# Attention with the order of VectorE's instructions changed within a round

## The chip, the cores and the metric

The kernel runs on all 8 cores of one Trainium2 chip, each core on its own part of the tokens, with no exchange between them. The time is that of the slowest core, in microseconds on the device. Three runs of the kernel before took 537.0, 537.98 and 538.1 us, median 537.98.

## What is computed

One pre-norm layer over `x` of 2 batches, 4096 tokens and 256 channels, in float32: local attention with a window of five tokens, then a product-key expert layer with 16384 experts. Cut to what matters:

```python
x = x + attn(layernorm(x))     # scores over tokens s-2 .. s+2, softmax, values
x = x + ffn(layernorm(x))

def ffn(inputs):               # batch norm over all tokens first
    q = (batchnorm(inputs) @ w_q.T) ...
    sim = q . keys_p                        # 8 heads, 2 x 64 keys
    indices, sc = top 8 of the 8 x 8 sums of the two top 8
    hmid = sigmoid(sc) * gelu(inputs . down[indices])
    return sum(hmid * up[indices])
```

The batch norm needs mean and variance of every channel over all tokens. Each core computes the attention of all tokens for these sums, and keeps only its own rows.

## The kernel before

It has an attention stage, which fills the first 240 us or so, and an expert stage behind it. The change touches the attention stage alone.

**Rounds.** The sequence is cut into 34 windows of 128 rows (124 of them new), for both batches at once (`NB` = 2). The rounds are software-pipelined: in round `i` every engine works on several windows. Every engine runs `attention(half, par)` with `i = 2 * half + par`, in the order of its own program; semaphores alone tie them together. The first five windows are the core's own (`OWN`), and their rows are stored to scratch in DRAM.

**VectorE in round `i`** (lines 1145 to 1246) does, in this order:

- `row_roots` (L1103 to 1124): seven steps of a reciprocal square root on a 128x4 tile, of which each reads what the one before wrote, so that each waits for its own signal (`root_step`). Between two steps one entry of the list `fill` is issued: the reciprocal of the softmax sums of window `i-2` (L1151), its two outputs (`output`, L1160: probabilities times values, scaled, plus residual), the statistics of the x rows of window `i+3` (`xa_stats`, L1175) and of the residual rows of window `i-2` (`x2_stats`, L1168).
- `nbias` (L1192), and the factor `rstd` times the tokens' counted mark (L1198), then the wait for that factor and the normalized rows `ln2` of window `i-3` (L1204, one instruction for each batch). GpSimd (L622) and ScalarE (L970) add these and their squares to the batch-norm sums.
- the rows' low part (L1216): transposed rows of window `i+1` in PSUM minus their rounded high part. It waits for ScalarE's copies (`lnT_ready`), and TensorE's next product (L734) waits for it (`lnT_split`).
- the mask (L1224, one for each batch), which waits for the scores (L764, `s_done`) and the values (`v_ready`).
- four aggregations of the statistics (L1239), the negated maximum of the masked scores (L1243, `nmax`), for which ScalarE's Exp waits, and `veps` (L1246), which the next round's first root step (L1114) reads.

**ScalarE in round `i`** (L936 to 979): the product's copy (L941), high part (L946) and fp32 copy (L947, `lnT_ready`) of the transposed rows of window `i+1`, values (L952), transposed probabilities (L956), normalized x rows of window `i+2` (L963), squares (L970), two Exps (L974), and in some rounds the rounding of one piece of an expert table (L984). Which rounds these are is `down_at`: two of three from round 3 on, until 16 pieces are done.

```python
        def down_at(i):
            three, k = divmod(i - DOWN_AT, 3)
            return 2 * three + k if k < 2 else -1
```

**TensorE in round `i`**: L734, the transposes L707, L749, L755, in rounds 22 to 25 a fold of the keys (L698), the scores L764, the output product L774. **GpSimd**: bias onto the residual rows (L600), the two additions to the sums (L622, L624), in table rounds the low part of the piece (L628). **SP**'s queue: in round `i` it waits for `x2_ready` (the outputs of window `i-2`), loads the x rows of window `i+4` (L447), then stores the core's own rows (L452, L457) and moves table pieces (L481, L477, L487). The x buffers are a ring of six, and so the outputs of window `i-2` release that load.

Of the kernel before, what the change touches and what calls it, by code (L numbers as in the profile page):

```python
# [19 lines left out]
def window_attention_peer_kernel(  # L20
# [33 lines left out]
    OWN = -(-S // QS)  # L54
# [24 lines left out]
    with ctx:  # L79
# [284 lines left out]
        def wait(eng, s, value):  # L364

            if value > 0:
                eng.wait_ge(s, value)
# [730 lines left out]
        def _(dve):  # L1098
# [46 lines left out]
            def attention(half, par):  # L1145
                i = 2 * half + par
                fill = []

                def reciprocal():
                    wait(dve, p_ready, i - 1)  # L1150
                    v.reciprocal(rcp[:, :], rsum[par][:, :]).then_inc(rcp_ready, 1)  # L1151

                def output(b):
                    if b == 0:
                        wait(dve, rcp_ready, i - 1)
                        wait(dve, o_done, i - 1)
                        wait(dve, xb_ready, i - 1)
                        wait(dve, x2_out[par], 16 * stored(i - 4))
                        wait(dve, ln2_ready, i - 3)
                    ins = v.scalar_tensor_tensor(x2[par][:, b, :], ps_o[:, b, :], rcp[:, b:b + 1],  # L1160
                                                 x_sb[(i - 2) % RING][:, b, :], ALU.mult, ALU.add)
                    if b == NB - 1:
                        ins.then_inc(x2_ready, 1)

                def x2_stats(b):
                    if b == 0:
                        wait(dve, x2_ready, i - 1)
                    ins = v.bn_stats(bst[:, NB + b, :], x2[par][:, b, :])  # L1168
                    if b == NB - 1:
                        ins.then_inc(x2_seen, 1)  # L1170

                def xa_stats(b):
                    if b == 0:
                        wait(dve, x_in[(i + 3) % RING], 16 * ((i + 3) // RING + 1))
                    ins = v.bn_stats(bst[:, b, :], x_sb[(i + 3) % RING][:, b, :])  # L1175
                    if b == NB - 1:
                        ins.then_inc(xa_seen, 1)
                if is_step(i - 2):
                    fill += [reciprocal, lambda: output(0), lambda: output(1)]
                if is_step(i + 3):  # L1180
                    fill += [lambda: xa_stats(0), lambda: xa_stats(1)]
                if is_step(i - 2):
                    fill += [lambda: x2_stats(0), lambda: x2_stats(1)]
                if i == STEPS + 1:
                    fill += [lambda: group_low(0)]
                if i == STEPS + 2:
                    fill += last_sums(STEPS - 2, 0)
                if is_step(i + 2) or is_step(i - 3):
                    wait(dve, veps_ready, i + 3)
                    wait(dve, ln_ready, min(i, STEPS - 2) + 1 if i >= 0 else 0)  # L1190
                    row_roots(rstd[par][:, :], rstd_p, ROOT * (i + 2), fill)
                    v.scalar_tensor_tensor(nbias[par][:, :], rstd_p[:, 0:NB], -1.0, mv[:, 0:NB, 0],  # L1192
                                           ALU.mult, ALU.mult).then_inc(norm_set, 1)
                    n = i - 3
                    if is_step(n):
                        if n == 0:
                            dve.wait_ge(late_in, 16 * 4)
                        v.tensor_scalar(rstd[par][:, NB:2 * NB], rstd_p[:, NB:2 * NB], counted_sb[:, n:n + 1], None,  # L1198
                                        ALU.mult).then_inc(counted_ready, 1)
                        dve.wait_ge(counted_ready, n + 1)  # L1200
                        wait(dve, ln2_out[1 - par], 16 * stored(n - 2))
                        wait(dve, stats_added, 2 * min(n - 1, STEPS - 2))
                        for b in range(NB):
                            last = v.tensor_scalar(ln2[1 - par][:, b, :], x2[1 - par][:, b, :], mv[:, NB + b, 0:1],  # L1204
                                                   rstd[par][:, NB + b:NB + b + 1], ALU.subtract, ALU.mult)
                        last.then_inc(ln2_ready, 1)
                else:
                    for f in fill:
                        f()
                if i == 0:  # L1210
                    mask_constant()
                if is_step(i + 1):
                    if i == -1:
                        split_products()
                    wait(dve, lnT_ready, i + 2)
                    v.tensor_tensor(lnT_lo[1 - par], ps_t, lnT_hi[1 - par], ALU.subtract).then_inc(lnT_split, 1)  # L1216
                    if i == -1:
                        split_values()
                if is_step(i):
                    mask = blocked_sb[:, 0, :] if i == 0 else blocked_sb[:, 1, :] if i == OWN - 1 else band[:, :]  # L1220
                    wait(dve, s_done, i + 1)
                    wait(dve, v_ready, i + 1)
                    for b in range(NB):
                        last = v.scalar_tensor_tensor(sm[:, b, :], ps_s[:, b, :], vu[par][:, b, H:H + 1],  # L1224
                                                      mask, ALU.add, ALU.add)
                    last.then_inc(masked, 1)
                ahead, behind = is_step(i + 3), is_step(i - 2)
                if ahead or behind:
                    if is_step(i + 2) or is_step(i - 3):
                        wait(dve, norm_set, i + 3)  # L1230
                    if is_step(i - 3):
                        wait(dve, ln2_ready, i - 2)
                    if ahead:
                        wait(dve, xa_seen, i + 4)
                    if behind:
                        wait(dve, x2_seen, i - 1)
                    dve.nop(nofuse=True)
                    for b in range(0 if ahead else NB, 2 * NB if behind else NB):
                        last = v.bn_aggr(mv[:, b, :], bst[:, b, :])  # L1239
                    last.then_inc(mv_ready, 1)  # L1240
                if is_step(i):
                    wait(dve, masked, i + 1)
                    v.tensor_reduce(nmax[:, :], sm, AX.X, ALU.max, negate=True).then_inc(nmax_ready, 1)  # L1243
                if ahead or behind:
                    wait(dve, mv_ready, i + 4)
                    v.tensor_scalar(veps, mv[:, :, 1], EPS, None, ALU.add).then_inc(veps_ready, 1)  # L1246

            def split_products():

# [264 lines left out]
```

## Time and profile before

| | |
|---|---|
| median of three runs | 537.98 us (537.0 to 538.1) |
| the profiled execution | 539.21 us |
| its span on the slowest core | 537.4 us |
| spans of the eight cores | 531.2 to 537.4 us |
| TensorE matmul busy | 482.8 us (90%) |
| VectorE busy | 456.0 us (85%) |
| ScalarE busy | 295.0 us (55%) |
| GpSimd busy | 235.6 us (44%) |

The trace is that of one profiled execution on the slowest core. All its times are counted from the start of the span. Busy time is an average over two stages with different limits, so the attention stage has to be read by itself, in order of time. An instruction's row gives its start and its length; on VectorE the next one may start before the length is over. Behind "idle before" stands how long the engine stood and what released it. PE is TensorE, DVE VectorE, ACT ScalarE, POOL GpSimd, SPq the DMA queue of SP. `flat`, `bank`, `both` and `room` are buffers that many tiles share, so one name stands for several tiles, and the line tells which is meant.

### The profile page before, as it was taken

How to read it: one execution, taken by the hardware profiler on the slowest of the kernel's cores; microseconds unless marked ns; L12 is line 12 of the kernel's file. 1: busy time of each engine (PE TensorE's matmuls, PEld its weight loads, DVE VectorE, ACT ScalarE, POOL GpSimd, SP SyncE). 2: the span in 40 equal slices, each digit the busy share in tenths (PEclk: the TensorE clock that was granted, in tenths of full speed). 3: DMA queues.
4: the chain of work that ended last, by engine and by line, in shares of the span. 5: the costliest groups of instructions: out<-in, count | busy, mean ns of one | idle time of the engine just before them, and what ended most of it. 6: DMA issues, size and time to landing. Idle time of an engine off the chain costs nothing.

```text
span 537.4 us, 14812 instructions; the slowest of 8 cores (531.2 to 537.4 us)
## 1 busy us (share of the span) xinstructions
PE 482.8 (90%) x5240; PEld 440.0 (82%) x5240; DVE 456.0 (85%) x1984; ACT 295.0 (55%) x728; POOL 235.6 (44%) x200
## 2 busy tenths in 40 slices
PE   3899889999999999878949798899989999975997
PEld 2799878998899998877848778889879898975887
DVE  2579799999998899973898987979869899799973
ACT  2389889899898888653532334233333334332222
POOL 1304767787776776737510132324314344233100
PEclk9999999999999999969989999899999999999999
DMA  5214655766534222008742664657746589687000
GB/s 144 73 44 114 199 160 176 215 179 195 178 99 139 80 91 87 1 4 272 239 153 72 206 190 145 187 178 220 221 156 204 186 247 302 194 252 241 16 13 11
DMA packets 53658, 81.73 MB, mean 152 GB/s; under 512 B 6096, under 2 KB 22480, under 8 KB 53584
## 3 DMA queue, kind: packets, MB, share of 16 engines
q1 hardware_dynamic: 53040, 80.26, 48.0%
q8 instruction: 42, 0.69, 0.5%
q10 hardware_dynamic: 544, 0.52, 0.3%
q14 instruction: 32, 0.26, 0.2%
HBM read 69.23 MB, written 11.53 MB: 150 GB/s over the span
## 4 chain that ended last, share of the span: by engine, by line
PE 32%; DVE 18%; issue 3%; ACT 1%; DMA 1%; POOL 0%; DVEq 0%; SPq 0%; ACTq 0%
PE bank L848 13%; PE bank L866 9%; PE bank L812 5%; PE both L879 4%; DVE topi L1314 3%; DVE grid L1412 3%; DVE cols_gate L1394 2%; DVE top L1308 1%; DVE room L1353 1%; DVE rows_hot L1383 1%; DMA down_lo<-down_lo_scratch 1%; DVE cols_hot L1383 1%; DVE room L1359 1%; DVE room L1351 1%; DVE besti L1338 1%
## 5 line engine op out<-in xcount | busy, mean ns | idle before, releaser
L649 POOL TENSOR_TENSOR wgt_lo<-grid,wgt_hi 128x512 fp32r<-128x512 f32 x48 | 64.9, 1351 | 130.3 <-DVE cols_gate L1394 93.3
L1036 ACT ACTIVATE wgt_hi<-grid 128x512 fp32r<-128x512 f32 x64 | 40.5, 632 | 78.1 <-PE bank L848 70.3
L1018 ACT ACTIVATE grid<-bank 128x512 f32<-128x512 f32 x64 | 38.3, 599 | 80.2 <-PE bank L866 80.2
L866 PE MATMUL bank<-ln_hi,down_hi 128*128 128x256 f32 x256 | 78.8, 308 | 0.9 <-DMA down_lo<-down_lo_scratch 0.9
L848 PE MATMUL bank<-up_hi,wgt_hi 128*128 128x256 f32 x256 | 78.4, 306 | 0.7 <-DVE xres L1372 0.6
L866 PE MATMUL bank<-ln_lo,down_hi 128*128 128x256 f32 x256 | 74.6, 291 | 0.0
L866 PE MATMUL bank<-ln_hi,down_lo 128*128 128x256 f32 x256 | 74.4, 290 | 0.0
L848 PE MATMUL bank<-up_hi,wgt_lo 128*128 128x256 f32 x256 | 72.9, 285 | 0.0
L734 PE MATMUL bank<-ln_hi,wgt_lo 128*128 128x256 f32 x272 | 59.4, 303 | 5.0 <-DVE ln_lo L1216 3.2
L879 PEld LDWEIGHTS both<-cols_gate,rows_hot 64*128 64x128 f16 x2048 | 31.0, 94 | 32.8 <-issue 27.4
L879 PE MATMUL both<-cols_gate,rows_hot 64*128 64x32 f16 x2048 | 36.8, 174 | 23.4 <-DVE grid L1412 22.7
L622 POOL TENSOR_TENSOR room<-room,flat 128x512 f32<-128x512 f32 x31 | 39.7, 1279 | 41.3 <-DVE flat L1204 41.3
L749 PE MATMUL bank<-wgt_hi,ln_hi 128*128 128x258 f32 x272 | 54.2, 297 | 0.9 <-DVE flat L1264 0.9
L848 PE MATMUL bank<-up_lo,wgt_hi 128*128 128x256 f32 x192 | 54.7, 285 | 0.0
L866 PEld LDWEIGHTS bank<-ln_hi,down_hi 128*128 128x128 f32 x256 | 51.3, 200 | 2.9 <-issue 1.4
L734 PEld LDWEIGHTS bank<-ln_hi,wgt_lo 128*128 128x128 f32 x272 | 45.0, 193 | 10.0 <-DVE ln_lo L1216 9.5
L866 PEld LDWEIGHTS bank<-ln_lo,down_hi 128*128 128x128 f32 x256 | 51.3, 200 | 1.4 <-issue 1.4
L848 PEld LDWEIGHTS bank<-up_hi,wgt_hi 128*128 128x128 f32 x256 | 48.9, 191 | 2.9 <-DVE wgt_lo L1402 1.5
L866 PEld LDWEIGHTS bank<-ln_hi,down_lo 128*128 128x128 f32 x256 | 51.2, 200 | 0.0
L1412 DVE TENSOR_TENSOR grid<-grid,both 128x512 f32<-128x512 f32 x64 | 43.4, 678 | 9.1 <-PE both L879 8.9
L848 PEld LDWEIGHTS bank<-up_hi,wgt_lo 128*128 128x128 f32 x256 | 49.2, 192 | 0.0
L600 POOL TENSOR_TENSOR flat<-flat 128x512 f32<-128x512 f32 x34 | 43.7, 1286 | 10.0 <-ACT flat L963 9.9
(156 smaller groups left out, 1384.1 us busy)
## 6 DMA issues: line engine op xcount, KB each, us to landing
up_lo<-up_lo_scratch SPq DMA_DIRECT2D x96, 256.0 KB, 3.7
down_lo<-down_lo_scratch SPq DMA_DIRECT2D x64, 256.0 KB, 4.1
flat<-x_tiles SPq DMA_DIRECT2D x34, 256.0 KB, 2.8
grid<-down_t SPq DMA_DIRECT2D x16, 256.0 KB, 4.6
down_lo_scratch<-down_lo SPq DMA_DIRECT2D x16, 256.0 KB, 3.5
grid<-up_c SPq DMA_DIRECT2D x16, 256.0 KB, 4.5
up_lo_scratch<-up_lo SPq DMA_DIRECT2D x16, 256.0 KB, 4.5
down_hi<-up_lo_scratch SPq DMA_DIRECT2D x16, 256.0 KB, 4.4
```

What stands on the lines that cost most here:

```text
L600: g.tensor_tensor(xb, xb, bv_sb[:, :].unsqueeze(1).broadcast_to([P, NB, H]), ALU.add).then_inc(xb_ready, 1)
L622: g.tensor_tensor(acc_mid[:, 0, :], acc_mid[:, 0, :], l2, ALU.add).then_inc(stats_added, 1)
L649: g.tensor_tensor(wgt_lo[m % 2][:, :, :].rearrange("p x (b t) -> p x b t", b=TS), of_unit(m), wgt_hi[m % 2].rearrange("p x (b t) -> p x b ...
L734: last = mm(ps_g[:, m, :], w, x_, start=(t_ == 0), stop=(t_ == len(terms) - 1))
L749: last = mm(ps_v[b], x_, w, start=(t_ == 0), stop=(t_ == len(terms) - 1))
L812: last = mm(ps_sim[m][:, :], lnbT[:, c, n % 2 * P:(n % 2 + 1) * P], fold[:, c, m * 512:(m + 1) * 512], start=(c == 0), stop=(c == HC - 1))
L848: last = mm(ps_y[:, t % 2, :], w[:, x, :], t_, start=(b == 0 and x == 0 and k == 0), stop=(b == TS - 1 and x == 2 * CS - 1 and k == 2))
L866: last = mm(ps_hid[s_ % 2][:, c * GT:(c + 1) * GT], w, x_, start=(m == 0), stop=(m == len(terms) - 1))
L879: last = mm(ps_gate[:, t % 2, j, :], rows_hot[s_ % 2][side, j // 2, :, j % 2], cols_gate[s_ % 2][side, m, j // 2, :, j % 2], start=(m == 0 ...
L1018: a(grid[d // ST % 2][:, :, d % ST, :, :].rearrange("p b c t -> p c b t"), ps_hid[d % 2][:, :].rearrange("p (c b t) -> p c b t", c=CS, b=S ...
L1036: a(wgt_hi[m % 2].rearrange("p x (b t) -> p x b t", b=TS), of_unit(m), ACT.Copy).then_inc(wgt_rounded, 1)
L1412: v.tensor_tensor(block_, block_, ps_gate[:, :, :, :].rearrange("p h j n -> p n j h"), ALU.mult).then_inc(gated, 1)
```

## The change

It reorders VectorE's attention rounds and nothing else.

- The rows' low part of window `i+1` (`split_rows`) is issued between the counted factor and its reader, where the round has both; otherwise it stays where it was.
- The two masks become `mask_scores(0)` and `mask_scores(1)`, each with its own increment of `masked`. The second is issued behind the aggregations, then `veps`, and the maximum last. It waits for `masked` to reach `2 * (i + 1)`.
- In the list `fill` the first x statistic moves from behind the two outputs to between the reciprocal and the first output.

```diff
--- before.py
+++ after.py
@@ -1146,6 +1146,18 @@
                 i = 2 * half + par
                 fill = []
 
+                def split_rows():
+                    wait(dve, lnT_ready, i + 2)
+                    v.tensor_tensor(lnT_lo[1 - par], ps_t, lnT_hi[1 - par], ALU.subtract).then_inc(lnT_split, 1)
+
+                def mask_scores(b):
+                    mask = blocked_sb[:, 0, :] if i == 0 else blocked_sb[:, 1, :] if i == OWN - 1 else band[:, :]
+                    if b == 0:
+                        wait(dve, s_done, i + 1)
+                        wait(dve, v_ready, i + 1)
+                    v.scalar_tensor_tensor(sm[:, b, :], ps_s[:, b, :], vu[par][:, b, H:H + 1],
+                                           mask, ALU.add, ALU.add).then_inc(masked, 1)
+
                 def reciprocal():
                     wait(dve, p_ready, i - 1)
                     v.reciprocal(rcp[:, :], rsum[par][:, :]).then_inc(rcp_ready, 1)
@@ -1176,9 +1188,13 @@
                     if b == NB - 1:
                         ins.then_inc(xa_seen, 1)
                 if is_step(i - 2):
-                    fill += [reciprocal, lambda: output(0), lambda: output(1)]
+                    fill += [reciprocal]
                 if is_step(i + 3):
-                    fill += [lambda: xa_stats(0), lambda: xa_stats(1)]
+                    fill += [lambda: xa_stats(0)]
+                if is_step(i - 2):
+                    fill += [lambda: output(0), lambda: output(1)]
+                if is_step(i + 3):
+                    fill += [lambda: xa_stats(1)]
                 if is_step(i - 2):
                     fill += [lambda: x2_stats(0), lambda: x2_stats(1)]
                 if i == STEPS + 1:
@@ -1197,6 +1213,8 @@
                             dve.wait_ge(late_in, 16 * 4)
                         v.tensor_scalar(rstd[par][:, NB:2 * NB], rstd_p[:, NB:2 * NB], counted_sb[:, n:n + 1], None,
                                         ALU.mult).then_inc(counted_ready, 1)
+                        if is_step(i + 1):
+                            split_rows()
                         dve.wait_ge(counted_ready, n + 1)
                         wait(dve, ln2_out[1 - par], 16 * stored(n - 2))
                         wait(dve, stats_added, 2 * min(n - 1, STEPS - 2))
@@ -1212,18 +1230,12 @@
                 if is_step(i + 1):
                     if i == -1:
                         split_products()
-                    wait(dve, lnT_ready, i + 2)
-                    v.tensor_tensor(lnT_lo[1 - par], ps_t, lnT_hi[1 - par], ALU.subtract).then_inc(lnT_split, 1)
+                    if not is_step(i - 3):
+                        split_rows()
                     if i == -1:
                         split_values()
                 if is_step(i):
-                    mask = blocked_sb[:, 0, :] if i == 0 else blocked_sb[:, 1, :] if i == OWN - 1 else band[:, :]
-                    wait(dve, s_done, i + 1)
-                    wait(dve, v_ready, i + 1)
-                    for b in range(NB):
-                        last = v.scalar_tensor_tensor(sm[:, b, :], ps_s[:, b, :], vu[par][:, b, H:H + 1],
-                                                      mask, ALU.add, ALU.add)
-                    last.then_inc(masked, 1)
+                    mask_scores(0)
                 ahead, behind = is_step(i + 3), is_step(i - 2)
                 if ahead or behind:
                     if is_step(i + 2) or is_step(i - 3):
@@ -1239,11 +1251,13 @@
                         last = v.bn_aggr(mv[:, b, :], bst[:, b, :])
                     last.then_inc(mv_ready, 1)
                 if is_step(i):
-                    wait(dve, masked, i + 1)
-                    v.tensor_reduce(nmax[:, :], sm, AX.X, ALU.max, negate=True).then_inc(nmax_ready, 1)
+                    mask_scores(1)
                 if ahead or behind:
                     wait(dve, mv_ready, i + 4)
                     v.tensor_scalar(veps, mv[:, :, 1], EPS, None, ALU.add).then_inc(veps_ready, 1)
+                if is_step(i):
+                    wait(dve, masked, 2 * (i + 1))
+                    v.tensor_reduce(nmax[:, :], sm, AX.X, ALU.max, negate=True).then_inc(nmax_ready, 1)
 
             def split_products():
```

## Rows read from the trace of the kernel before

**Rows 1.** Spans and granted clocks, the slowest core.

```profile
core 7: 537.4 us, clock 0.977
```

**Rows 2.** Busy time (instructions) of each engine, PE clock, DMA share, GB/s, 76 to 153 us.

```profile
76.00:153.00 77.00, 74.06 (x558) 69.10 (x559) 75.60 (x374) 70.18 (x194) 62.28 (x50) 1.00 0.61 185
```

**Rows 3.** VectorE in order of time: start, length (us), line, operation, operands, count.

```profile
104.11 0.15 DVE L1192 SCALAR_TENSOR_TENSOR nbias<-bank,mv 128x2 f32<-128x2 f32 x1
104.17 0.21 DVE L1198 TENSOR_SCALAR rstd<-bank,counted_sb 128x2 f32<-128x2 f32 x1
104.42 0.73 DVE L1204 TENSOR_SCALAR flat<-flat,mv,rstd 128x256 f32<-128x256 f32 x2
105.07 0.68 DVE L1216 TENSOR_TENSOR ln_lo<-bank,ln_hi 128x512 fp32r<-128x512 f32 x1
105.67 0.60 DVE L1224 SCALAR_TENSOR_TENSOR flat<-bank,flat 128x128 f32<-128x128 f32 x2
106.19 0.37 DVE L1239 BATCH_NORM_AGGREGATE mv<-bst 128x2 f32<-128x6 f32 x4
106.47 0.39 DVE L1243 TENSOR_REDUCE nmax<-flat 128x2 f32<-128x256 f32 x1
106.78 0.15 DVE L1246 TENSOR_SCALAR bank<-mv 128x4 f32<-128x4 f32 x1
106.96 0.16 DVE L1114 TENSOR_SCALAR rstd<-bank 128x4 uint32<-128x4 uint32 x1
...
107.16 0.17 DVE L1116 SCALAR_TENSOR_TENSOR bank<-bank,rstd 128x4 f32<-128x4 f32 x1
107.37 0.48 DVE L1160 SCALAR_TENSOR_TENSOR flat<-both,rcp,flat 128x256 f32<-128x256 f32 x1
107.77 0.16 DVE L1117 TENSOR_TENSOR bank<-bank,rstd 128x4 f32<-128x4 f32 x1
...
108.30 0.42 DVE L1175 BATCH_NORM_STATS2 bst<-flat 128x6 f32<-128x256 f32 x1
108.63 0.15 DVE L1119 SCALAR_TENSOR_TENSOR bank<-bank,rstd 128x4 f32<-128x4 f32 x1
```

**Rows 4.** ScalarE in order of time, a step with a table piece, one without.

```profile
106.89 0.41 ACT L974 ACTIVATE flat<-flat,nmax 128x128 f32<-128x128 f32 x1 [0.35 <-DVE nmax L1243]
...
109.41 0.59 ACT L947 ACTIVATE flat<-bank 128x512 f32<-128x512 f32 x1
...
112.66 0.41 ACT L974 ACTIVATE flat<-flat,nmax 128x128 f32<-128x128 f32 x1 [0.35 <-DVE nmax L1243]
...
114.65 0.60 ACT L947 ACTIVATE flat<-bank 128x512 f32<-128x512 f32 x1
```

**Rows 5.** TensorE in order of time, the first output product of two rounds.

```profile
105.09 1.13 PE L774 MATMUL both<-flat 128*128 128x256 f32 x4 [0.43 <-ACT flat L956]
...
110.87 0.48 PE L774 MATMUL both<-flat 128*128 128x256 f32 x1 [0.26 <-ACT flat L956]
```

**Rows 6.** Waits, 40 to 76 us: us in total, times, longest.

```profile
DVE flat L1204 <- DVE rstd L1198: 1.7, 2, 0.9
...
DVE bst L1175 <- DMA flat<-x_tiles: 1.2, 1, 1.2
```

**Rows 7.** Waits, 80 to 220 us, VectorE on TensorE.

```profile
DVE flat L1224 <- PE bank L764: 4.0, 4, 1.2
```

**Rows 8.** DMA issues at 60 us and at 103 us: KB, us to landing.

```profile
flat<-x_tiles SPq DMA_DIRECT2D x1, 256.0 KB, 6.7
...
flat<-x_tiles SPq DMA_DIRECT2D x1, 256.0 KB, 2.8
```

**Rows 9.** GpSimd's last addition and VectorE's normalized rows, in order of time.

```profile
109.12 1.28 POOL L600 TENSOR_TENSOR flat<-flat 128x512 f32<-128x512 f32 x1
...
162.20 1.28 POOL L600 TENSOR_TENSOR flat<-flat 128x512 f32<-128x512 f32 x1
...
162.99 0.96 DVE L1204 TENSOR_SCALAR flat<-flat,mv,rstd 128x256 f32<-128x256 f32 x2
```

## The prediction

> **What bounds the kernel now.** I read first the spans of the cores: the slowest one, core 7, has 537.4 us [rows 1], and its profiled execution took 539.21 us, 1.23 us above the median of the three runs. Then busy time by stretch: between 76 and 153 us, deep in the attention stage, VectorE is busy 75.60 of 77 us with 374 instructions, and TensorE 74.06 [rows 2]. VectorE issues 28 instructions in a full round, so this is 13.4 rounds of 5.76 us. Then VectorE in order of time, from `nbias` of one round into the root steps of the next, with hardly a gap [rows 3]. What the reader is to see there is the distance from one start to the next. `nbias` takes 0.15 us but the next instruction starts 0.06 us after it; `veps` takes 0.15 too, but `L1114`, which reads it, starts 0.18 after it. So an instruction that depends on the one before pays the whole duration and a signal, and an independent one hides that. Then ScalarE in the same stretch [rows 4]: the first Exps of two rounds lie 5.77 us apart (106.89, 112.66). It idles 0.35 us ahead of each Exp shown, for the negated maximum, and the rest is packed. A step that also rounds a piece of the table needs 3.11 us from its first Exp (106.89) to the end of the fp32 copy of the rows (109.41 + 0.59); one that rounds none 2.59 (112.66 to 114.65 + 0.60). TensorE waits 0.26 to 0.43 us a round for the transposed probabilities [rows 5], so it has 5.34 to 5.51 us of work in a round. VectorE sets the pace, with two engines close behind.
>
> I number rounds by the window whose scores VectorE masks. Rounds 8 to 21 and 27 to 30 are regular; 6 and 7 wait for DMAs [rows 6], 22 to 25 for TensorE, which folds the keys there [rows 7]. By `down_at`, two rounds in three from 3 on, 16 in all, round a table piece after their Exps.
>
> **The change part by part.** The first edit, the rows' low part behind the counted factor: today the factor and its reader lie 0.25 us apart (104.17, 104.42). The split does not need the factor, so it may start 0.06 us after it (as `nbias` and factor) at best, 0.21 (the factor's duration) at worst; `ln2` then follows 0.60 later, by when the factor is long there. That frees 0.04 to 0.19 us; I take 0.17, as the nearest row is the 0.06. The same edit makes a new wait: the split now stands 0.65 us earlier, ahead of both `ln2` instructions, and needs ScalarE's copy of the rows; behind it in VectorE's order are `ln2`, the mask and the maximum, and for that maximum ScalarE's next Exp waits. `ln2` comes 0.4 us later in the round (0.60 less the 0.17). GpSimd's two additions wait for it, whose sums nobody needs before the stage ends, and ScalarE's squares, the last thing ahead of the Exps, where ScalarE idles 0.35 [rows 4]; what exceeds that would lengthen the round.
>
> The second edit, half of the mask behind the aggregations: from the first mask to `L1114` it is 1.29 us today (105.67 to 106.96). Afterwards: mask 0.26, four aggregations 0.28, second mask to the reduction 0.38 (0.34 of the mask and 0.04 of signal, with `veps` inside), the reduction to `L1114` 0.31, as from reduction to `veps` today; sum 1.23. It frees 0.06 us. But the maximum itself ends 1.31 us after the first mask instead of 1.19.
>
> The third edit, an x statistic between reciprocal and output: the output starts 0.21 us after `L1116`, where `nbias` and its successor need 0.06 [rows 3]. Whether the reciprocal's signal or the output's five waits make up the rest, 0.33 us of statistic (108.30 to 108.63) lies ahead of both. It frees 0 to 0.15 us; I take 0.13. It also puts the wait for the x load ahead of the outputs, and these 0.4 us later; behind them are SP's next x load and the store of the residual rows. Loads mostly land in 2.8 us [rows 8], so that costs nothing from round 8 on, as the last rival works out. Removed or added is no arithmetic, only one semaphore increment a round.
>
> VectorE alone: 5.77 − 0.17 − 0.06 − 0.13 = 5.41 us a round. Now the loop through ScalarE: Exp to end of the copy 3.11, signal 0.04, split 0.60, `ln2` 0.65, first mask to maximum 1.31, signal 0.03 (106.86 to 106.89): 5.74 us where the step before rounds a table piece, 5.22 where not. Today that loop has no `ln2` in it and a shorter tail, some 4.97, so it was hidden. Hence:
>
> - Nine of rounds 8 to 21 follow a table step: 5.77 to 5.74, together −0.3.
> - Rounds 9, 12, 15, 18, 21 and 27 follow none: 5.41, less a new collision. `ln2` starts today 0.21 us before GpSimd ends its last addition (109.12 + 1.28 against 110.19, one round after 104.42) and still takes 0.73. In a round 0.36 shorter they overlap 0.42, as GpSimd wins back some 0.15 of its own wait for the squares. In a folding round they overlapped 0.49 (162.20 + 1.28 against 162.99) and the two `ln2` took 0.96 [rows 9]. Between nothing at 0.21 and 0.23 at 0.49 I take 0.17 (bounds 0 and 0.3). That leaves 0.19 a round, −1.1.
> - Rounds 28 to 30 have neither table nor the fourth addition: 3 × 0.36, −1.1.
> - Rounds 31 and 32 load no x: 0.21 each, −0.4.
> - Rounds 6 and 7 wait on DMAs. In front of `ln2` VectorE stands 1.7 us in two waits there, of which the split can cover 0.6 each, but the outputs now stand behind the late x loads: +0.2 (bounds −1.2 and +2; near the middle, because an output's delay of 0.4 and the late maximum take most of the cover back).
> - Rounds 22 to 25: TensorE is the bound and stays so, 0. Rounds up to 5 and 26 change by some 0.1 each way and are left out. What lies behind the attention stage is untouched and moves up.
>
> Sum −2.7 us: the profiled execution 536.5, the median **535.3 us**.
>
> **The rivals.** *The collision is paid in full.* `ln2` waits until GpSimd's addition has ended, so 0.42 us in each of the six rounds take more than the 0.36 gained; these rounds stay at 5.77 and 1.1 us of the gain are lost: 536.4. For it: `ln2` is lengthened at all; against it: by less than half of an overlap of 0.49, and not at all at 0.21 [rows 9]. 0.08. The Trainium skill has this as a rule, in "SBUF — State Buffer", section "The single rule": such a `tensor_scalar` and a GpSimd addition share a port pair under an exclusive lock, and the later one is blocked until the other has finished. By that rule the trace agrees that the two collide, not that all of the overlap is paid.
>
> *The order is indifferent.* If VectorE empties between any two instructions, nothing can be hidden and the edits do nothing: 537.98. For it speaks that busy time already covers 98% of the stretch [rows 2]; against it the 0.06 and 0.18 us above [rows 3]. This is what the Trainium skill has in "VectorE: DVE Perf Modes", section "The DRAIN you can't avoid": no next instruction before the pipeline is empty, and a semaphore costs nothing extra. No change also comes out if TensorE needs its upper bound of 5.51, which with the collision's 0.3 leaves the six rounds nothing and rounds 28 to 30 0.26 each, and rounds 6 and 7 lose 1: −0.3 − 0.8 − 0.4 + 1 = −0.5, 537.5. Together 0.19.
>
> *ScalarE's copy is not late.* The loop of 5.74 is a sum of distances in packed queues; if its pieces follow faster once VectorE comes out of a wait, by 0.33 us together, the nine rounds fall to 5.41 too: −3.0 more, 532.3; without the collision 531.3. Against it stands that ScalarE's work from Exp to copy is gapless [rows 4] and VectorE's from split to maximum too [rows 3]. 0.13.
>
> *The x load becomes the pace (slower).* An output releases the next x load; the next round's statistic waits for it. Today 5.77 us lie between; the change takes away 1.34 (statistic 0.40, outputs 0.47 twice) and the round's 0.36, so 4.1 us are left. A landing of over 4.1 us then stops each round, which lasts landing + 1.34 + 0.1 us. At 60 us a load took 6.7 [rows 8], and the statistic stood 1.2 us for it. Were three rounds more to run at 6.5 us, each would take 7.9, together +6.4 − 2.7: 541.7; one such round decides nothing, from two on the change loses. Against it: the next loads behind that stretch land in 2.8. 0.11.
>
> **How the numbers follow.** The forecast has 0.49. Faster: it, the collision and the copy that is not late, 0.70; the same (within 0.2%, 1.1 us, about what a measurement of this kernel can tell from no change): the indifferent order, 0.19; slower: the x load, 0.11. The forecast's own range, by the bounds of the split (0.04), the collision and rounds 6 and 7, is 533.9 to 536.8. The stated range takes in the middle of the fast rival, 532.0, and the lower part of no change, up to 537.6; left out are the rest of these and the slow rival, about 2 in 10.
>
> **What would show it.** Right: in rounds after a table step VectorE idles some 0.2 to 0.4 us ahead of the split, released by ScalarE's copy, and the round is 5.74; in rounds 28 to 30 it is 5.41 with no such wait; output follows `L1117` by 0.07, split the factor by 0.06, `L1114` the reduction by 0.31; `ln2` lengthens to about 0.9 in rounds 12, 15, 18 and 21. Wrong: 5.41 also after table steps, 5.77 everywhere, or x loads ahead of the statistics past 75 us.

## The result, and the profile after

In runs side by side the kernel before took 538.1 us (median) and the changed one 535.4; the ratio of their times is 0.9944, with a 95% interval of 0.9926 to 0.9962. It is faster, by 0.56%. The forecast was 535.3 us, in a range of 532.0 to 537.6. In some executions some of the cores show a lower granted clock and a longer span; the ratios leave these out, and rows are read from a core at its usual clock.

The profiled execution of the changed kernel took 535.6 us. Its slowest core is core 3; core 7 is the one that was slowest before [rows 1]:

```profile
core 3: 533.8 us, clock 0.965
...
core 7: 532.2 us, clock 0.965
```

In the kernel before the cores reach round 2 up to 4.4 us apart, so stages are compared on all eight. I take the start of `L1114` as a round's mark on each core, and the median over the eight cores (us):

| | round 2 to 5 | 5 to 9 | 9 to 21 | 21 to 26 | 26 to 31 | 31 to 36 | 2 to 36 |
|---|---|---|---|---|---|---|---|
| before | 17.30 | 26.89 | 69.29 | 33.74 | 29.07 | 24.46 | 200.77 |
| the change | 17.14 | 27.15 | 68.18 | 33.70 | 27.62 | 24.64 | 198.41 |

The attention stage gives 2.4 us. It comes from rounds 9 to 21 (1.1) and 26 to 30 (1.45); the other stretches gain and lose at most 0.3 us each. VectorE of core 3 in order of time, two rounds (`L1151` is the split, `L1158` the mask, `L1222` the normalized rows, `L1260` the maximum, `L1257` `veps`, `L1187` the x statistics, `L1172` the outputs):

```profile
100.45 0.21 DVE L1214 TENSOR_SCALAR rstd<-bank,counted_sb 128x2 f32<-128x2 f32 x1
100.86 0.69 DVE L1151 TENSOR_TENSOR ln_lo<-bank,ln_hi 128x512 fp32r<-128x512 f32 x1 [0.20 <-ACT flat L947]
101.47 0.72 DVE L1222 TENSOR_SCALAR flat<-flat,mv,rstd 128x256 f32<-128x256 f32 x2
102.11 0.34 DVE L1158 SCALAR_TENSOR_TENSOR flat<-bank,flat 128x128 f32<-128x128 f32 x1
102.38 0.37 DVE L1251 BATCH_NORM_AGGREGATE mv<-bst 128x2 f32<-128x6 f32 x4
102.66 0.32 DVE L1158 SCALAR_TENSOR_TENSOR flat<-bank,flat 128x128 f32<-128x128 f32 x1
102.90 0.15 DVE L1257 TENSOR_SCALAR bank<-mv 128x4 f32<-128x4 f32 x1
103.01 0.42 DVE L1260 TENSOR_REDUCE nmax<-flat 128x2 f32<-128x256 f32 x1
103.35 0.15 DVE L1114 TENSOR_SCALAR rstd<-bank 128x4 uint32<-128x4 uint32 x1
...
103.53 0.17 DVE L1116 SCALAR_TENSOR_TENSOR bank<-bank,rstd 128x4 f32<-128x4 f32 x1
103.61 0.42 DVE L1187 BATCH_NORM_STATS2 bst<-flat 128x6 f32<-128x256 f32 x1
103.95 0.15 DVE L1117 TENSOR_TENSOR bank<-bank,rstd 128x4 f32<-128x4 f32 x1
104.01 0.47 DVE L1172 SCALAR_TENSOR_TENSOR flat<-both,rcp,flat 128x256 f32<-128x256 f32 x1
...
109.08 0.15 DVE L1114 TENSOR_SCALAR rstd<-bank 128x4 uint32<-128x4 uint32 x1
...
111.91 0.21 DVE L1214 TENSOR_SCALAR rstd<-bank,counted_sb 128x2 f32<-128x2 f32 x1
112.04 0.68 DVE L1151 TENSOR_TENSOR ln_lo<-bank,ln_hi 128x512 fp32r<-128x512 f32 x1
112.64 0.88 DVE L1222 TENSOR_SCALAR flat<-flat,mv,rstd 128x256 f32<-128x256 f32 x2
...
114.67 0.15 DVE L1114 TENSOR_SCALAR rstd<-bank 128x4 uint32<-128x4 uint32 x1
```

From the bottom of the first round: `L1114` follows the reduction by 0.34 us where it followed `veps` by 0.18 [rows 3]; the first mask to `L1114` takes 1.24 us (102.11 to 103.35) where it took 1.29. The statistic stands 0.08 behind `L1116`, the output 0.06 behind `L1117`, where the output stood 0.21 behind `L1116`. In the round that follows no table step (mark 109.08) the split starts 0.13 us after the factor and nothing waits. In the first round shown the split waits 0.20 us for ScalarE's copy of the rows: mark 97.62 to 103.35 and 103.35 to 109.08 are 5.73 us, 109.08 to 114.67 is 5.59. What the reader is to see in that last round is the length of `L1222`: 0.88 us, not 0.72. GpSimd's addition of the same stretch:

```profile
111.77 1.27 POOL L600 TENSOR_TENSOR flat<-flat 128x512 f32<-128x512 f32 x1
```

It ends at 113.04, and `ln2` started at 112.64: they overlap 0.40. The waits of the changed kernel from 80 to 220 us (total, times, longest):

```profile
DVE flat L1158 <- PE bank L764: 5.8, 5, 1.6
...
DVE ln_lo L1151 <- ACT flat L947: 2.6, 13, 0.2
```

Thirteen rounds now have a wait ahead of the split, of 0.2 us each: twelve behind a table step, and round 32. VectorE waits for the scores in round 33 too, besides the four rounds of before [rows 7]; in the kernel before that wait was 0.21 us and lay behind 220 us. TensorE's scores and VectorE there:

```profile
207.20 1.06 PE L764 MATMUL bank<-flat 128*128 128x128 f32 x8
...
212.66 1.06 PE L764 MATMUL bank<-flat 128*128 128x128 f32 x8
...
218.11 1.06 PE L764 MATMUL bank<-flat 128*128 128x128 f32 x8
```

```profile
219.20 0.35 DVE L1158 SCALAR_TENSOR_TENSOR flat<-bank,flat 128x128 f32<-128x128 f32 x1 [0.62 <-PE bank L764]
```

The scores start 5.46 and 5.45 us apart. TensorE goes from product to product without an idle time in these rows: it has become the bound here, and the mask of round 33 waits 0.62 us for it.

### The profile page after: what moved, and what is told of

It reads as the page before. It is cut to its first block, busy times and chain, and to the rows that moved or that the text cites. A ratio compares the mean times of both kernels' runs of the same rounds, so it can differ in the third digit from the quotient of the medians.

```text
span 533.8 us, 14812 instructions; the slowest of 8 cores (527.7 to 533.8 us)
## 1 busy us (share of the span) xinstructions
PE 478.3 (90%) x5240; PEld 437.7 (82%) x5240; DVE 450.7 (84%) x1984; ACT 295.0 (55%) x728; POOL 235.4 (44%) x200
## 4 chain that ended last, share of the span: by engine, by line
PE 33%; DVE 17%; issue 3%; ACT 2%; DMA 1%; POOL 0%; DVEq 0%; SPq 0%; ACTq 0%
PE bank L848 13%; PE bank L866 11%; PE bank L812 5%; PE both L879 4%; DVE grid L1426 3%; DVE topi L1328 2%; DVE cols_gate L1408 2%; DVE room L1367 1%; DMA down_lo<-down_lo_scratch 1%; DVE top L1322 1%; DVE rows_hot L1397 1%; DVE room L1373 1%; DVE cols_hot L1397 1%; DVE room L1365 1%; DVE wgt_lo L1416 1%
```

## The experiments

The marks are again those of `L1114`, medians over the cores in us. The three versions with GpSimd's bias cut short are not in the table, as they leave out work. For two others no ratio is on record.

| | 5 to 9 | 9 to 21 | 26 to 31 | 2 to 36 | ratio of times |
|---|---|---|---|---|---|
| before | 26.89 | 69.29 | 29.07 | 200.77 | 1 |
| the change | 27.15 | 68.18 | 27.62 | 198.41 | 0.9944 (0.9926 to 0.9962) |
| third edit alone (x statistic) | 27.84 | 68.53 | 28.53 | 200.07 | 0.9968 (0.9946 to 0.9991) |
| first edit alone (split) | 26.23 | 67.73 | 28.23 | 197.28 | 0.9920 (0.9900 to 0.9940) |
| second edit alone (mask) | 26.80 | 69.55 | 28.80 | 200.47 | 0.9997 (0.9984 to 1.0010) |
| second and third, no first | 27.93 | 68.82 | 28.31 | 200.27 | 1.0002 (0.9965 to 1.0039) |
| first, and third from round 9 on | 26.18 | 67.17 | 27.72 | 196.26 | 0.9904 (0.9881 to 0.9927) |
| the change, rounding behind the copies | 27.11 | 67.58 | 27.53 | 198.15 | none |
| the change, rounding behind the probabilities | 27.34 | 66.49 | 27.80 | 196.61 | 0.9919 (0.9897 to 0.9942) |
| the same, third edit from round 9 on | 26.12 | 66.45 | 27.80 | 195.55 | 0.9913 (0.9891 to 0.9936) |
| the change, third edit from round 9 on | 26.27 | 68.21 | 27.62 | 197.77 | none |

**The edits one by one.** The third alone, split and masks as before:

```diff
-                    fill += [reciprocal, lambda: output(0), lambda: output(1)]
+                    fill += [reciprocal]
...
+                    fill += [lambda: xa_stats(0)]
...
+                    fill += [lambda: output(0), lambda: output(1)]
...
+                    fill += [lambda: xa_stats(1)]
```

> The third edit alone: one x statistic between the reciprocal and the first output, split and masks as before. Theory (an independent instruction hides what a dependent one pays): the stretch from L1114 to the counted factor falls from 2.98 to 2.83 us as in the changed kernel, the split does not wait, all 18 regular rounds (8 to 21, 27 to 30) take 5.62 us instead of 5.77, together -2.7 us, ratio about 0.995. Rival, order is indifferent: rounds stay at 5.77, ratio 1.000. Rival, x loads become the pace: statistics wait for x loads past 75 us and the time rises.

From `L1114` to the factor it is 2.83 us and most rounds take 5.64. But every third or so takes 5.83 to 5.88, as `ln2` meets GpSimd's addition there, and rounds 5 to 8 lose 0.95 us, so the stage gains 0.7 us and not 2.7. The waits of core 1 from 40 to 80 us:

```profile
DVE bst L1187 <- DMA flat<-x_tiles: 4.4, 2, 2.6
```

The same wait totals 1.2 us in the kernel before, on core 7 [rows 6]; in rounds 5 to 8 it takes 3.8 to 4.4 us on the eight cores, and 0.8 to 1.5 before. The order is not indifferent, and the x loads do hold up the rounds, but only where they land late.

The first alone:

```diff
                 if is_step(n):
...
+                        if is_step(i + 1):
+                            split_rows()
                         dve.wait_ge(counted_ready, n + 1)
...
+                    if not is_step(i - 3):
+                        split_rows()
```

> The first edit alone: the split between the counted factor and the normalized rows. Theory: VectorE alone would need 5.77 - 0.12 = 5.65; the loop Exp to copy 3.11, signal 0.04, split 0.60, normalized rows 0.65, mask to maximum 1.19, signal 0.03 is 5.62, so it stays just hidden: 5.65 in all 18 regular rounds, no wait ahead of the split above 0.05 us, -2.2 us, ratio 0.996. Rival (the split always has to wait, it is the moved split that costs): rounds after a table step stay at 5.74 and the split waits 0.1 to 0.2 us.

As expected: 5.65 in every regular round, with no wait ahead of the split.

```profile
98.48 0.16 DVE L1114 TENSOR_SCALAR rstd<-bank 128x4 uint32<-128x4 uint32 x1
...
101.46 0.21 DVE L1210 TENSOR_SCALAR rstd<-bank,counted_sb 128x2 f32<-128x2 f32 x1
101.59 0.68 DVE L1151 TENSOR_TENSOR ln_lo<-bank,ln_hi 128x512 fp32r<-128x512 f32 x1
...
104.12 0.16 DVE L1114 TENSOR_SCALAR rstd<-bank 128x4 uint32<-128x4 uint32 x1
...
109.77 0.16 DVE L1114 TENSOR_SCALAR rstd<-bank 128x4 uint32<-128x4 uint32 x1
```

The marks lie 5.64 and 5.65 apart, and the split follows the factor by 0.13. This edit alone moves the stage by 3.5 us, more than all three together and more than the 2.2 expected: rounds 5 to 8 give 0.66 us and round 26 0.34 that the theory had left out.

The second alone:

```diff
                 if is_step(i):
-                    mask_scores(0), mask_scores(1), aggregations, maximum, veps
+                    mask_scores(0), aggregations, mask_scores(1), veps, maximum
```

(The diff names the calls; their code is that of the change.)

> The second edit alone: one mask behind the aggregations, the maximum last. Theory: first mask to L1114 falls from 1.29 to 1.23 us, regular rounds take 5.71, -1.1 us, ratio 0.998; the Exps come 0.12 us later in the round and ScalarE's 0.35 us of idle time hides that. Rival: the later maximum is paid by ScalarE's chain, rounds stay at 5.77 or lengthen, ratio 1.000.

Uncollided rounds take 5.70 or 5.71, as the theory has it; but every third or so takes 5.91 to 5.95, with `ln2` at 0.95 us. Rounds 9 to 21 lose 0.26 us and rounds 26 to 30 gain 0.27. The rival's ratio is right, by the collision, which neither theory named here.

The second and the third without the first (the diff is against the change):

```diff
-                        if is_step(i + 1):
-                            split_rows()
                         dve.wait_ge(counted_ready, n + 1)
...
-                    if not is_step(i - 3):
-                        split_rows()
+                    split_rows()
```

> The change without its first edit: x statistic and mask moved, the split behind the normalized rows as before. Theory: without the split ahead of the normalized rows the loop through ScalarE is 3.11 + 0.04 + 0.60 + 1.31 + 0.03 = 5.09 us and hidden again, so all 18 regular rounds take 5.77 - 0.15 - 0.06 = 5.56 with no wait ahead of the split, after table steps too, and the normalized rows collide less with GpSimd. -3.8 us, ratio 0.993, faster than the whole change, whose rounds after a table step take 5.73. Rival (the wait is VectorE's cost wherever the split stands, or TensorE is the bound there): rounds after table steps stay at 5.73 and the ratio is above that of the change, 0.9944.

The theory was wrong by far. Rounds of 5.56 are there, without a wait, but every third one takes 6.05 to 6.14. The ratio is above that of the change, as the rival had it, but no round stays at 5.73. GpSimd and VectorE at such a round:

```profile
87.40 1.29 POOL L624 TENSOR_TENSOR room<-room,flat 128x512 f32<-128x512 f32 x1 [0.44 <-ACT flat L970]
...
89.92 1.28 POOL L600 TENSOR_TENSOR flat<-flat 128x512 f32<-128x512 f32 x1
```

```profile
90.44 1.24 DVE L1220 TENSOR_SCALAR flat<-flat,mv,rstd 128x256 f32<-128x256 f32 x2
```

`ln2` (here `L1220`) starts 0.76 us before GpSimd's addition ends (91.20) and takes 1.24 us, 0.51 more than 0.73. The other row says why the addition is late: GpSimd stood 0.44 us for ScalarE's squares. With the split behind `ln2`, `ln2` comes so early in the round that its squares are not ready when GpSimd wants them, and the chain of four additions slips towards the next `ln2`. On the slowest core of each run GpSimd waits up to 0.52 us for the squares in rounds 9 to 20 here, up to 0.31 with the second or the third edit alone, and 0.1 before; in the change and with the first edit alone it never waits for them there. So the first edit does not only hide a signal; it also moves `ln2` out of GpSimd's way.

**The wait ahead of the split.** The rounding of the table piece goes behind ScalarE's copies of the rows (this diff and those below are against the change):

```diff
                     a(lnT[1 - par], ps_t, ACT.Copy).then_inc(lnT_ready, 1)
+                n = down_at(i - 1)
+                if 0 <= n < ST:
+                    round_table(down_hi, n, down_staged)
...
-                n = down_at(i)
-                if 0 <= n < ST:
-                    round_table(down_hi, n, down_staged)
```

> The whole change, and ScalarE rounds its table piece behind the copies of the rows instead of behind the Exps. Theory (in rounds after a table step the split waits because the 0.52 us of rounding lie ahead of the copy): no wait ahead of the split, all regular rounds with a fourth GpSimd addition 5.58 (5.43 and 0.15 of collision) where the change has 5.73, rounds 28 to 30 stay at 5.43. -1.4 us against the change, ratio to the kernel before 0.992. Rival (VectorE's copy wait comes from TensorE's transposes, not from the rounding): the split still waits 0.2 us and rounds after table steps stay at 5.73.

Neither theory nor rival: some rounds fell to 5.44, but others take 5.74 to 5.80 where 5.58 had been expected, and the split still waited in seven of the thirteen rounds 9 to 21. To take the collision out of the picture, GpSimd's value bias was cut to 8 channels, first in the change, then in this version.

```diff
-                    g.tensor_tensor(xb, xb, bv_sb[:, :].unsqueeze(1).broadcast_to([P, NB, H]),
+                    g.tensor_tensor(xb[:, :, 0:8], xb[:, :, 0:8], bv_sb[:, 0:8].unsqueeze(1).broadcast_to([P, NB, 8]),
                                     ALU.add).then_inc(xb_ready, 1)
```

> The whole change, but GpSimd adds the value bias to 8 of 256 channels only (the other channels of the residual rows lack it), so that its last addition of a round is short. Theory (collision): rounds 9, 12, 15, 18, 21 and 27 fall from 5.58 to 5.43 and the normalized rows take 0.73 in all of them; rounds after a table step stay at 5.73, as these wait for ScalarE. Rival (5.58 is TensorE's or ScalarE's bound in these rounds): they stay at 5.58.

VectorE on core 4, in order of time:

```profile
102.59 0.15 DVE L1114 TENSOR_SCALAR rstd<-bank 128x4 uint32<-128x4 uint32 x1
...
105.83 0.69 DVE L1151 TENSOR_TENSOR ln_lo<-bank,ln_hi 128x512 fp32r<-128x512 f32 x1 [0.20 <-ACT flat L947]
...
108.32 0.15 DVE L1114 TENSOR_SCALAR rstd<-bank 128x4 uint32<-128x4 uint32 x1
...
111.88 0.72 DVE L1222 TENSOR_SCALAR flat<-flat,mv,rstd 128x256 f32<-128x256 f32 x2
...
113.76 0.15 DVE L1114 TENSOR_SCALAR rstd<-bank 128x4 uint32<-128x4 uint32 x1
```

A round after a table step keeps its 0.20 of wait and its 5.73 us; the next one, 5.59 in the change, takes 5.44, with `ln2` at 0.72. `ln2` takes 0.73 in every one of rounds 9 to 21, and some 0.88 in five of them in the change. The 0.15 was the collision.

> Both at once: the whole change, ScalarE's rounding behind the copies, and GpSimd's value bias on 8 of 256 channels only. Theory: neither wait nor collision is left, all regular rounds take VectorE's 5.43 us, or what TensorE needs if that is more: rounds 31 to 33 of the change took 5.45 there. Rival (a third limit, such as ScalarE's 5.42 us of work in a table step plus its waits): rounds after table steps above 5.5.

Rounds of 5.75 to 5.80 are left, so there is a further limit. ScalarE and TensorE of core 0 (`L984` is the rounding, `L959` the transposed probabilities, `L941` the copy of the next product):

```profile
104.72 0.84 ACT L941 ACTIVATE flat<-bank,c_sb 128x256 f32<-128x256 f32 x2 [0.35 <-PE bank L734]
...
106.40 0.65 ACT L984 ACTIVATE down_hi<-grid 128x512 fp32r<-128x512 f32 x1
...
107.44 0.42 ACT L959 ACTIVATE flat<-both 128x256 f32<-128x256 f32 x1
...
110.48 0.84 ACT L941 ACTIVATE flat<-bank,c_sb 128x256 f32<-128x256 f32 x2 [0.36 <-PE bank L734]
```

```profile
107.92 1.13 PE L774 MATMUL both<-flat 128*128 128x256 f32 x4 [0.24 <-ACT flat L959]
108.70 0.47 PE L734 MATMUL bank<-ln_hi,wgt_lo 128*128 128x256 f32 x1
```

It is a loop of its own: probabilities end at 107.86, the output product starts 0.06 later, the next product 0.78 after that, and ScalarE's copy of it at 110.48, after 0.36 us of waiting; from the start of one such copy to that of the probabilities there are 2.72 us, with the rounding in between. From `L941` to `L941` it is 5.76. The rounding had been moved out of one loop into another. A place outside of both is between the probabilities and the normalized x rows:

```diff
                     copy_fold(i - FOLD_AT)
+                n = down_at(i - 1)
+                if 0 <= n < ST:
+                    round_table(down_hi, n, down_staged)
                 if is_step(i + 2):
                     wait(act, norm_set, i + 3)
...
-                n = down_at(i)
-                if 0 <= n < ST:
-                    round_table(down_hi, n, down_staged)
```

> The whole change, and ScalarE rounds its table piece between the transposed probabilities and the normalized x rows: behind the copies of the rows and behind what TensorE's output product waits for. Theory: neither the loop Exp, copy, split, maximum nor the loop probabilities, output product, next product, copy holds the rounding any more (5.22 and 5.24 us), so the split never waits; what is left is the collision in rounds that follow four GpSimd additions. Rounds 9, 11, 12, 14, 15, 17, 18 and 20 take 5.58, rounds 10, 13, 16 and 19 5.43; from L1114 of round 9 to that of round 21 66.4 us, where the change has 68.2. Rival (ScalarE's 5.42 us of work in a table step is itself the limit, with some wait in each): table rounds at 5.6 to 5.8 and 68 us.

This came out as expected, 66.5 us from round 9 to round 21 in the median. VectorE's first root steps and normalized rows in order of time:

```profile
105.55 0.15 DVE L1114 TENSOR_SCALAR rstd<-bank 128x4 uint32<-128x4 uint32 x1
...
109.11 0.87 DVE L1222 TENSOR_SCALAR flat<-flat,mv,rstd 128x256 f32<-128x256 f32 x2
...
111.14 0.16 DVE L1114 TENSOR_SCALAR rstd<-bank 128x4 uint32<-128x4 uint32 x1
...
114.69 0.86 DVE L1222 TENSOR_SCALAR flat<-flat,mv,rstd 128x256 f32<-128x256 f32 x2
...
116.71 0.15 DVE L1114 TENSOR_SCALAR rstd<-bank 128x4 uint32<-128x4 uint32 x1
```

The marks lie 5.59 and 5.57 apart where `ln2` takes 0.87 or 0.86, and no split waits in the stretch. With the short bias as well:

> The same, with GpSimd's value bias on 8 of 256 channels only. Theory: wait, TensorE loop and collision are all gone: 5.43 to 5.46 us in all regular rounds, VectorE's own length or TensorE's work, and 65.3 us from round 9 to round 21. Rival (a further limit): rounds stay at 5.5 or above.

The first root steps of four rounds:

```profile
108.57 0.15 DVE L1114 TENSOR_SCALAR rstd<-bank 128x4 uint32<-128x4 uint32 x1
...
114.00 0.15 DVE L1114 TENSOR_SCALAR rstd<-bank 128x4 uint32<-128x4 uint32 x1
...
119.43 0.15 DVE L1114 TENSOR_SCALAR rstd<-bank 128x4 uint32<-128x4 uint32 x1
...
124.86 0.15 DVE L1114 TENSOR_SCALAR rstd<-bank 128x4 uint32<-128x4 uint32 x1
```

The marks lie 5.43 apart, three times. From round 9 to round 21 two cores take 65.2 us, as expected; the other six each wait once, 0.17 to 0.72 us, for an x load and take 65.5 to 66.1. The median is 65.75. So the change's regular rounds are accounted for: 5.43 is VectorE's own, 0.15 the collision, 0.3 ScalarE's rounding in the loop to the split.

**Rounds 5 to 8, and a faster version.** The third edit from round 9 on only:

```diff
+                x_first = i >= 9
...
-                if is_step(i + 3):
+                if is_step(i + 3) and x_first:
                     fill += [lambda: xa_stats(0)]
...
-                    fill += [lambda: xa_stats(1)]
+                    fill += [lambda: xa_stats(1)] if x_first else [lambda: xa_stats(0), lambda: xa_stats(1)]
```

> The first edit in full and the third from round 9 on only, no second edit. Theory: rounds 5 to 8 together take 26.5 to 26.9 us as without the third edit (28.3 with it alone), as no x load stands ahead of the outputs there; table rounds 5.62 by the loop with the early maximum; rounds 9, 12, 15, 18, 21, 27 VectorE's 5.50 and 0.1 of collision; 28 to 30 5.50. From L1114 of round 2 to that of round 36 196.3 us, where the first edit alone has 197.3 and the change 198.4; ratio 0.990. Rival (the early x statistic makes GpSimd's collision worse in table rounds as well): table rounds at 5.65 or above and no gain on the first edit alone, 0.992.

> The whole change, with the x statistic ahead of the outputs from round 9 on only. Theory (an x load that lands late holds up the outputs and with them the next x load): rounds 5 to 8 take some 26.3 us instead of the 27.1 of the change (median over the cores), rounds from 9 on as in the change, 68.2 to round 21. Rival (these rounds are set by DMAs alone, whatever VectorE's order): 27.1.

> What the experiments point to: all three edits, the x statistic moved from round 9 on only, and ScalarE's rounding between the transposed probabilities and the normalized x rows. Theory: rounds 5 to 8 26.2 us as with the x loads behind the outputs, rounds 9 to 20 66.4 as with the rounding moved, so 195.6 us from L1114 of round 2 to that of round 36 (the change 198.4, before 200.8); ratio about 0.989. Rival (the faster rounds run into the DMA-bound stretch, which gives no more than it has): rounds 5 to 8 near 27 us and the ratio at 0.992.

In what they were built for, all three did as expected: the first and third edits 196.26 us from round 2 to 36 for 196.3, the change with the late start 26.27 us in rounds 5 to 8 for 26.3, and the last version 195.55 us for 195.6. Two numbers missed: rounds 5 to 8 of the first of them take 26.18 us and not 26.5 to 26.9, and the ratio of the last is 0.9913 and not 0.989, though its rounds 5 to 8 take 26.12 and not the rival's 27. VectorE in the first of them, a round after a table step (`L1215` is the factor):

```profile
103.20 0.16 DVE L1114 TENSOR_SCALAR rstd<-bank 128x4 uint32<-128x4 uint32 x1
...
106.04 0.21 DVE L1215 TENSOR_SCALAR rstd<-bank,counted_sb 128x2 f32<-128x2 f32 x1
106.26 0.69 DVE L1151 TENSOR_TENSOR ln_lo<-bank,ln_hi 128x512 fp32r<-128x512 f32 x1
...
108.81 0.16 DVE L1114 TENSOR_SCALAR rstd<-bank 128x4 uint32<-128x4 uint32 x1
```

The round takes 5.61 us, and the split starts 0.22 behind the factor instead of 0.13: without the second edit, too, the split comes late once VectorE's own round is shorter than the loop.

With the split ahead of `ln2`, rounds 5 to 8 take 26.1 to 26.3 us where the outputs stand ahead of the x statistic, and 27.1 to 27.3 where not; with the split behind `ln2` it is 26.8 to 26.9 and 27.8 to 27.9. So VectorE's order does count there. The last version has the shortest attention stage, 2.9 us less than the change; the intervals of the ratios of all versions near 0.991 overlap, and only that they beat the kernel before is certain, not which is the best of them.

## Why the prediction was right, and where its steps were off

- *VectorE's own round.* Forecast 5.41, measured 5.43. The x statistic frees 0.15 (forecast 0.13), the mask 0.05 to 0.06 (0.06), the split 0.12 (0.17): it starts 0.13 us after the factor, not 0.06. The factor lasts 0.21 us and `nbias` 0.15, which may be why.
- *The loop through ScalarE.* Forecast 5.74 after a table step, with a wait of 0.2 to 0.4; measured 5.73 and 0.20. With the rounding out of the loop the rounds take 5.43 and 5.58. The prediction tells the wait as one that the first edit makes. By its own sum with the earlier maximum the loop is 5.62: the first edit alone hides that behind VectorE's 5.65, and where the third edit shortens VectorE's own round to 5.51, rounds after a table step take 5.61. So the wait needs a round of VectorE that is shorter than the loop, and the later maximum adds 0.12 to the loop.
- *The collision.* Forecast 0.17 of lengthening in rounds 12, 15, 18 and 21, measured 0.15 to 0.16. The rival by which the whole overlap is paid did not come: these rounds take 5.58, not 5.77. But it was nearer than its chance says: over the runs a recorded overlap of 0.21 cost nothing, 0.28 cost 0.03, 0.40 cost 0.15, 0.49 cost 0.23, 0.76 cost 0.51, so all beyond 0.25 us is paid in full. The Trainium skill ("SBUF — State Buffer", "The single rule" in the section "Who interferes with whom") has an exclusive lock, under which the later instruction is blocked until the other has finished; the rows agree with it but for these 0.25 us.
- *Rounds 28 to 30.* Forecast 3 × 0.36, measured 5.43 each: 3 × 0.34.
- *Rounds 31 and 32: this term failed.* Forecast −0.4 us; from round 31 to 36 the stage is 0.18 us longer. Round 31 was shorter by 0.20, as forecast, but then TensorE, with 5.45 us of work a round, was behind: round 32 stayed at 5.32, with 0.17 of wait ahead of the split on core 3, and round 33 grew by 0.36, with 0.62 ahead of the mask. The bound had been given (5.34 to 5.51), but not carried into rounds that VectorE would do in 5.1.
- *Rounds 6 and 7.* Forecast +0.2, measured +0.26 from round 5 to 9. It is the balance of two larger terms, as the prediction had it: the first edit alone gives 0.66 us there, the third alone costs 0.95. VectorE's wait for x loads in these rounds goes from 1.4 to 4.4 us (median over the cores), its other waits from 2.3 to 0.4. The slow rival thus exists, but lasts two rounds; with the rounds at 5.43 us single waits for x loads come back.
- *The indifferent order* falls: two edits that only reorder change the marks by 0.15 and 0.06. The Trainium skill, in "VectorE: DVE Perf Modes", section "The DRAIN you can't avoid", has the next instruction wait for an empty pipeline, and adds that one which is not held starts earlier; the rows agree with the addition, as independent instructions start 0.06 us after one of 0.15. Its measurement, in which a semaphore costs nothing extra, does not carry over to these short instructions: one that waits for its predecessor's signal starts 0.18 us after it.
- *The range.* The prediction's own range ends at 536.8, but its bound of +2 for rounds 6 and 7 alone gives 537.1, so it is narrower than its bounds.
- *Behind the stage* nothing was forecast, and the medians of the times differ by 2.7 us, the attention stage by 2.4; the rest is within what the measurement can tell.

That 535.4 lies 0.1 from the forecast is in part luck. Rounds 31 to 33 miss by 0.6 us and round 22 grows by 0.18; round 26 (0.26 shorter) and rounds 2 to 4 (0.16), which were left out, make up 0.4 of that. So the stage gives 2.4 where the sum has 2.7, and the medians happen to lie 2.7 apart.

What the prediction did not see at all is how the edits are worth against each other. The sum was near because each kind of regular round was bounded by its own loop; the single edits, taken as terms of 0.17, 0.06 and 0.13, are not additive. The first alone gains 3.5 us, the other two together 0.5, and all three 2.4.

## What to carry to other kernels

When one engine's order is packed tighter, work out for each kind of round the loops through the other engines with the new order, not only the engine's own length: here one instruction moved ahead put 0.65 us into a loop that had 0.8 to spare, a later maximum added 0.12, and the shorter own round did the rest. Then look at what the moved instruction keeps apart: two of the edits shorten VectorE's own round and still lose most of their gain, since they let an instruction run into a GpSimd addition. And measure edits one at a time by the length of a round: that tells 0.05 us apart, where the time of the kernel can't tell 1 us.

## What was not expected of the hardware

The collision of `ln2` with GpSimd's addition has an offset and a slope of one: 0.25 us of recorded overlap free, the rest paid in full, up to 0.58 us on an instruction pair of 0.73. Only the first of the two instructions gets longer. Whether the addition lets go before its recorded end, or `ln2` does 0.25 us of work that it cannot hold up, the runs do not separate.

And the collision closes a loop. Where `ln2` releases four additions of GpSimd, the last one ends 5.11 us after that `ln2`, and the next `ln2`, which runs into it, ends 0.47 us later (rows of the change and of the versions with the rounding behind the probabilities): in the latter, such rounds take 5.58 us where VectorE's own work needs 5.43.
